# The end of attention and the start of the experts: the last two token tiles written out, their row scatters mixed

## The diff under test

Tiles 14 and 15 leave the loop and are written out. Tile 15 gets probability buffers of its own (endTh, endTl), converted in two halves, its readout goes to bank 0, its router to bank 6 with buffers of its own; its probabilities are transposed while tile 14 is still being read out, and tile 14's router moves behind tile 15's readout. VectorE mixes the inverse root of tile 15 (ten steps in place of thirteen) with tile 14's choice of experts, whose steps become functions of their own. GpSimd sends four scatters of tile 14, four of tile 15, and then one of each in turn; each expert list's first load waits for the scatters of both tiles. In the part left out, the counts of the waits follow (LANDED = 48 in place of 32, for one more scatter on each semaphore), `choose` is split without a change of its steps, and `rank`, `place_first` use bank 6 for tile 15.

```diff
@@ -241,8 +245,9 @@
         SUMX = SUMM[:, :, :].rearrange("p b d -> p (b d)")
-        rh = f16(SUMX, 0, (KC, P))
-        rl = f16(SUMX, KC * P // 2, (KC, P))
+        rh = [f16(SUMX, 0, (KC, P)), f16(HT, 1024, (KC, P))]
+        rl = [f16(SUMX, KC * P // 2, (KC, P)), f16(HT, 1280, (KC, P))]
+        endTh, endTl = f16(HT, 0, (KEYC, P)), f16(HT, 512, (KEYC, P))
@@ -547,12 +552,13 @@
-            def scatter_rows(t):
+            def scatter_rows(t, columns=range(TOPK)):
                 pool.wait_ge(s_pos, t + 1)
-                for c in reversed(range(TOPK)):
+                for w in columns:
+                    c = TOPK - 1 - w
                     pool.indirect_dma_start(d_row, bass.IndirectOffsetOnAxis(ap=POS[:, t % ZN, c:c + 1], axis=0),
-                                            ZR[:, t % ZN, :], None).then_inc(s_ids[t % ZN] if t < NT - 1 else s_add[TOPK - 1 - c], 16)
+                                            ZR[:, t % ZN, :], None).then_inc(s_ids[t % ZN] if t < NT - 2 else s_add[w], 16)
@@ -561,8 +567,13 @@
             pool.iota(PADS[:, :, C_ID].bitcast(I32), pattern=[[P, 1 + SPARES]], base=NTOK, channel_multiplier=1).then_inc(s_pd, 1)
-            for t in range(10, NT):
+            for t in range(10, NT - 2):
                 scatter_rows(t)
+            scatter_rows(NT - 2, range(4))
+            scatter_rows(NT - 1, range(4))
+            for w in range(4, TOPK):
+                scatter_rows(NT - 2, (w,))
+                scatter_rows(NT - 1, (w,))
@@ -754,9 +765,15 @@
+            def last_probs_hi(n):
+                act.wait_ge(s_pt, NT + n)
+                act.activation(endTh[:, 4 * n:4 * n + 4, :], PS[:, 4 + n, :].rearrange("p (c n) -> p c n", n=P), ACT.Copy, scale=P_S)\
+                    .then_inc(s_pth, 1)
+
             def router_hi(t):
+                last = t == NT - 1
                 act.wait_ge(s_rt, t + 1)
-                act.activation(rh, PS[:, 7, :].rearrange("p (k n) -> p k n", n=P), ACT.Copy, scale=H_S).then_inc(s_rhi, 1)
+                act.activation(rh[last], PS[:, 7 - last, :].rearrange("p (k n) -> p k n", n=P), ACT.Copy, scale=H_S).then_inc(s_rhi, 1)
@@ -773,9 +790,8 @@
             exp_tile(0)
-            for t in range(NT + 1):
-                if t < NT:
-                    probs_hi(t)
+            for t in range(NT - 1):
+                probs_hi(t)
                 if t + QA < NT:
@@ -783,10 +799,14 @@
                     router_hi(t - 1)
-                if t + 1 < NT:
-                    exp_tile(t + 1)
+                exp_tile(t + 1)
                 if t:
                     router_exp(t - 1)
+            for n in range(2):
+                last_probs_hi(n)
+            for t in range(NT - 2, NT):
+                router_hi(t)
+                router_exp(t)
@@ -1248,17 +1268,28 @@
-            def readout_add(t):
+            def last_probs_lo(n):
+                dve.wait_ge(s_pth, NT + n)
+                v.scalar_tensor_tensor(endTl[:, 4 * n:4 * n + 4, :], PS[:, 4 + n, :].rearrange("p (c n) -> p c n", n=P), P_S,
+                                       endTh[:, 4 * n:4 * n + 4, :], ALU.mult, ALU.subtract).then_inc(s_ptl, 1)
+
+            def readout_scale(t):
                 p, b = t % 2, t // TT
...
                 v.tensor_tensor(attn[:, p, 4:5], attn[:, p, 3:4], valid[:, b:b + 1], ALU.mult).then_inc(s_rv, 1)
+
+            def readout_sum(t, bank=6):
+                dve.wait_ge(s_rv, t + 1)
+                dve.wait_ge(s_rd, t + 1)
+                v.scalar_tensor_tensor(xt(t), PS[:, bank, :], attn[:, t % 2, 4:5], xt(t), ALU.mult, ALU.add).then_inc(s_xr, 1)
+
+            def readout_add(t):
+                readout_scale(t)
                 if t:
                     place_first(t - 1)
-                dve.wait_ge(s_rv, t + 1)
-                dve.wait_ge(s_rd, t + 1)
-                v.scalar_tensor_tensor(xt(t), PS[:, 6, :], attn[:, p, 4:5], xt(t), ALU.mult, ALU.add).then_inc(s_xr, 1)
+                readout_sum(t)
@@ -1266,34 +1297,56 @@
             def router_lo(t):
+                last = t == NT - 1
                 dve.wait_ge(s_rhi, t + 1)
-                v.scalar_tensor_tensor(rl, PS[:, 7, :].rearrange("p (k n) -> p k n", n=P), H_S, rh, ALU.mult, ALU.subtract)\
+                v.scalar_tensor_tensor(rl[last], PS[:, 7 - last, :].rearrange("p (k n) -> p k n", n=P), H_S, rh[last], ALU.mult, ALU.subtract)\
                     .then_inc(s_rlo, 1)
...
@@ -1354,8 +1405,83 @@
                     ffn_add(B - 1, range(t, t + 1))
-            place_first(NT - 1)
-            place(NT - 1)
+
+            def root_start(n):
+
+                steps = (ROUNDS + NT) * NEWTON + n * SHORT
+                var, half, y, work = (nw[:, i, n:n + 1] for i in range(4))
+                dve.wait_ge(s_mv, ROUNDS * TT + stats + (n + 1))
+                v.tensor_scalar(var, mv[:, n, 1:2], EPS, None, ALU.add).then_inc(s_nw, 1)
+                v.tensor_scalar(half, mv[:, n, 1:2], EPS, -0.5, ALU.add, ALU.mult).then_inc(s_nw, 1)
+                dve.wait_ge(s_nw, steps + 1)
+                v.tensor_scalar(work.bitcast(I32), var.bitcast(I32), 1, None, ALU.logical_shift_right).then_inc(s_nw, 1)
+                dve.wait_ge(s_nw, steps + 3)
+                v.tensor_scalar(y.bitcast(I32), work.bitcast(I32), -1, MAGIC, ALU.mult, ALU.add).then_inc(s_nw, 1)
+
+            def root_square(n, i):
+                half, y, work = (nw[:, j, n:n + 1] for j in range(1, 4))
+                dve.wait_ge(s_nw, (ROUNDS + NT) * NEWTON + n * SHORT + (4 + 2 * i))
+                v.scalar_tensor_tensor(work, y, half, y, ALU.mult, ALU.mult).then_inc(s_nw, 1)
+
+            def root_refine(n, i):
+                y, work = (nw[:, j, n:n + 1] for j in range(2, 4))
+                dve.wait_ge(s_nw, (ROUNDS + NT) * NEWTON + n * SHORT + (5 + 2 * i))
+                v.scalar_tensor_tensor(y, work, 1.5, y, ALU.add, ALU.mult).then_inc(s_nw, 1)
+
+            def last_stats(n, tile):
+                v.bn_stats(st[:, n, :], xt(tile)).then_inc(s_bn, 1)
+
+            def last_moments(n):
+                dve.wait_ge(s_bn, ROUNDS * TT + stats + (n + 1))
+                v.bn_aggr(mv[:, n, :], st[:, n, :]).then_inc(s_mv, 1)
+
+            def last_normalise(n, tile):
+                dve.wait_ge(s_ids[tile % ZN], scatters_of(tile))
+                dve.wait_ge(s_nw, (ROUNDS + NT) * NEWTON + (n + 1) * SHORT)
+                tile_normalise(ZR[:, tile % ZN, 0:D], tile, n).then_inc(s_nr, 1)
+
+            a, b = NT - 2, NT - 1
+            last_probs_lo(0)
+            readout_scale(a)
+            place_first(a - 1)
+            place(a - 1)
+            readout_sum(a)
+            last_probs_lo(1)
+            dve.wait_ge(s_xr, a + 1)
+            last_stats(0, a)
+            last_moments(0)
+            root_start(0)
+            for i in range(3):
+                root_square(0, i)
+                root_refine(0, i)
+            last_normalise(0, a)
+            readout_scale(b)
+            readout_sum(b, 0)
+            dve.wait_ge(s_xr, b + 1)
+            last_stats(1, b)
+            router_lo(a)
+            last_moments(1)
+            root_start(1)
+            logits_scale(a)
+            root_square(1, 0)
+            top8(a)
+            root_refine(1, 0)
+            top8_replace(a)
+            root_square(1, 1)
+            select(a)
+            root_refine(1, 1)
+            root_square(1, 2)
+            selected_sum(a)
+            root_refine(1, 2)
+            selected_inverse(a)
+            last_normalise(1, b)
+            routing_weights(a)
+            place_first(a)
+            place(a)
+            router_lo(b)
+            choose(b)
+            place_first(b)
+            place(b)
@@ -1660,20 +1786,22 @@
                     pe.wait_ge(s_qlo, t + 2)
-                wait(pe, s_rk, t)
-                transpose_tile(ZR[:, t % ZN, 0:D], s_rt)
+                if t < NT - 1:
+                    wait(pe, s_rk, t)
+                transpose_tile(ZR[:, t % ZN, 0:D], s_rt, 7 - (t == NT - 1))
             def logits(t):
+                last = t == NT - 1
                 pe.wait_ge(s_rlo, t + 1)
                 for k in range(KC):
-                    last = three(PS[:, 7, 0:NE], rh[:, k, :], rl[:, k, :], gkh[:, k, :], gkl[:, k, :], k == 0, k == KC - 1)
-                last.then_inc(s_lg, 1)
+                    done = three(PS[:, 7 - last, 0:NE], rh[last][:, k, :], rl[last][:, k, :], gkh[:, k, :], gkl[:, k, :], k == 0, k == KC - 1)
+                done.then_inc(s_lg, 1)
...
                 pe.wait_ge(s_ss, t + 1)
-                out = PS[:, 7, NE:2 * NE]
+                out = PS[:, 7 - (t == NT - 1), NE:2 * NE]
                 mm(out, tri[:, 0, :], SEL[:, :], start=True, stop=False)
@@ -1687,8 +1815,9 @@
                 b = t // TT
+                bank, hi, lo = (6, pTh, pTl) if t < NT - 1 else (0, endTh, endTl)
                 for c in chunks:
```

(88 more changed lines are left out.)

## What the kernel has to compute

```python
x = x + _L0_xattn_ref(_layernorm(x), ctx_2048, ...)          # mixer
x = x + _L0_ffn_ref(_layernorm(x), ...)                      # Hadamard FFN
# masked attention on the context, 2048 tokens in 16 tiles of 128, 1024 keys, D = 512
h = _layernorm(x)
scores = jnp.where(mask, jnp.einsum('bsd,bmd->bsm', h, ctx) / sqrt(D), -1e30)
x = x + jnp.einsum('bsm,bmd->bsd', softmax(scores), ctx)
# mixture of experts: 8 of 32 experts for each token
h = _layernorm(x)
w, chosen = top_k(softmax(h @ gate_kernel), 8);  w = w / w.sum(-1, keepdims=True)
# rows sorted by expert; silu(h @ gate_proj) * (h @ up_proj) @ down_proj, weighted, added per token
```

## Baseline

| | |
|---|---|
| time, median of 3 runs | 1490.92 us (1490.09 to 1492.52) |
| span of the profiled execution | 1455.9 us |
| TensorE busy | 1382.7 us (95%) |
| VectorE, ScalarE, GpSimd busy | 1028.7, 505.4, 383.1 us |
| chain that ended last, by engine | PE 78%, DVE 10%, DMA 4%, issue 3% |
| stretch 804 to 817 us: TensorE busy, granted clock | 8.62 us, 0.92 |
| 817 to 824 us | 6.93 us, 0.66 |
| 824 to 844 us | 2.72 us, 0.61 |
| 844 to 851 us | 5.40 us, 0.50 |
| 862 to 900 us | 38.00 us, 1.00 |

### One profiled run, no edit

One profiled execution on the slowest core, in us unless ns is written; L12 is line 12 of the kernel. 1 busy time (PEld: TensorE's weight loads), 2 busy tenths in 40 slices (PEclk: granted clock), 3 DMA queues, 4 the chain that ended last, 5 costly groups with the idle time before them and its releaser, 6 DMA issues.

```text
span 1455.9 us, 27004 instructions
## 1 busy us (share of the span) xinstructions
PE 1382.7 (95%) x7525; PEld 753.4 (52%) x7526; DVE 1028.7 (71%) x2472; ACT 505.4 (35%) x915; POOL 383.1 (26%) x313
## 2 busy tenths in 40 slices
PE   4899999999999999999999579999999999999997
PEld 2344444444444444455555246666665666666664
DVE  7879856975896656688887646666666666666664
ACT  0454544434334443432222123333333333333332
POOL 1000000000000000015656633434343344344443
PEclk9899999999999999999999779999999999999999
DMA  9975776767666678738668777999999889999785
GB/s 373 379 289 189 254 254 221 242 205 228 209 220 220 223 258 289 259 134 317 248 253 304 282 211 206 243 225 263 234 255 234 217 227 233 237 226 224 155 153 87
DMA packets 132696, 345.04 MB, mean 237 GB/s; under 512 B 15008, under 2 KB 19616, under 8 KB 125728
## 3 DMA queue, kind: packets, MB, share of 16 engines
q1 hardware_dynamic: 73488, 206.72, 42.1%
q0 software_dynamic: 34640, 85.74, 25.6%
q10 hardware_dynamic: 24512, 51.89, 11.0%
HBM read 192.68 MB, written 151.62 MB: 236 GB/s over the span
## 4 chain that ended last, share of the span: by engine, by line
PE 78%; DVE 10%; DMA 4%; issue 3%; ACT 1%; ACTq 1%; SPq 1%; POOL 1%; DVEq 0%; POOLq 0%
PE PS L1508 21%; PE PS L1510 20%; PE PS L1509 20%; PE PS L1740 5%; PE PS L1768 2%; PE PS L1769 2%; DMA CST<-in_kv 2%; PE PS L1757 1%; PE PS L1758 1%; DMA split_experts<-HT 1%; PE PS L1651 1%; ACTq L100 1%; DMA X<-in_x 1%; PE PS L1685 1%; DVE HT L1059 1%
## 5 line engine op out<-in xcount | busy, mean ns | idle before, releaser
L576 POOL DMA_INDIRECT out<-BIG,EX x159 | 247.2, 1555 | 356.3 <-issue 177.2
L1508 PE MATMUL PS<-BIG 128*128 (+1 forms) x795 | 268.9, 338 | 5.4 <-DVE BIG L1409 3.7
L1509 PE MATMUL PS<-BIG 128*128 (+1 forms) x795 | 269.1, 338 | 0.0
L1510 PE MATMUL PS<-BIG 128*128 (+1 forms) x795 | 269.1, 338 | 0.0
L1508 PE MATMUL PS<-HT,BIG 128*128 128x512 f16 (+1 forms) x512 | 194.1, 379 | 3.6 <-DVE HT L1043 1.4
L1509 PE MATMUL PS<-HT,BIG 128*128 128x512 f16 (+1 forms) x512 | 194.0, 379 | 0.0
L1510 PE MATMUL PS<-HT,BIG 128*128 128x512 f16 (+1 forms) x512 | 194.0, 379 | 0.0
L554 POOL DMA_INDIRECT rows_by_expert<-HT,POS x128 | 124.3, 971 | 103.4 <-DVE POS L1306 69.0
L1508 PE MATMUL PS<-BIG,EX 128*128 128x512 f16 (+1 forms) x384 | 147.1, 383 | 3.0 <-DVE EX L1248 3.0
L1509 PE MATMUL PS<-BIG,EX 128*128 128x512 f16 (+1 forms) x384 | 147.1, 383 | 0.0
L1510 PE MATMUL PS<-BIG,EX 128*128 128x512 f16 (+1 forms) x384 | 147.0, 383 | 0.0
(11 more groups left out here) (244 smaller groups left out, 2236.9 us busy)
## 6 DMA issues: line engine op xcount, KB each, us to landing
BIG<-rows_by_expert ACTq DMA_DIRECT2D x159, 280.0 KB, 5.6
HT<-in_experts SPq DMA_DIRECT2D x64, 640.0 KB, 4.7
BIG<-split_experts SPq DMA_DIRECT2D x32, 1152.0 KB
split_experts<-HT SPq DMA_DIRECT2D x96, 320.0 KB, 2.2
CST<-in_kv SPq DMA_DIRECT2D x64, 256.0 KB, 4.8
split_context<-RT SPq DMA_DIRECT2D x64, 256.0 KB, 4.7
BIG<-split_context SPq DMA_DIRECT2D x7, 2048.0 KB, 12.2
rows_by_expert<-X SPq DMA_DIRECT2D x32, 280.0 KB, 7.6
```

The source lines that it names most:

```text
L576: pool.indirect_dma_start(a_out, bass.IndirectOffsetOnAxis(ap=IDY[:, u % V:u % V + 1], axis=0), yt[u % V], None, compute_op=ALU.add).then_ ...
L1508: mm(out, lh, rh, start=first, stop=False)
L1509: mm(out, lh, rl, start=False, stop=False)
L1510: return mm(out, ll, rh, start=False, stop=last_group)
```

## Expected

The hand-over from attention to the experts, not a busy engine, was taken as the bound. Earlier row numbers and tile 15's earlier scatters sum to 7.5 to 8 us: 1490.9 - 7.9 = 1483.0 us, range 1480.0 to 1486.5.

## Measured

New time over old: 0.9978, so close to no change.

The kernel after took 1489.42 us (median of 20 runs, 1483.00 to 1491.41), the kernel before 1491.44 us (median of 20, 1489.32 to 1499.30). The ratio is 0.9978, 95% interval 0.9968 to 0.9988: a gain of 3.3 us (1.8 to 4.8; the two medians lie 2.0 us apart) where 7.9 were forecast. The direction held; the time lies above the range.

A forecast was written before the change was run, and what follows sets the result against it.

The forecast's parts named there:

- The readout of tile 15 ends 5 to 6 us earlier.: TensorE, attention's end: with own buffers and bank, tile 15's probabilities are copied during tile 14's readout; its readout ends 5 to 6 us earlier.
- Tile 14's places come 3 us earlier.: VectorE: tile 14's router interleaved with tile 15's normalisation, so tile 14's row numbers come at about 823, 3 us earlier.
- Tile 15's places come 7.5 us earlier, its first scatter 8.1.: VectorE and GpSimd: tile 15's row numbers at 828, 7.5 us earlier; its first scatter at 828.5 against 836.63, 8.1 earlier.
- the first write of pad rows: Pad rows, like the table, hang on tile 15's selection and were to move with it by some 7.5 us.
- Four scatters of the other tile ahead in place of eight: GpSimd: tile 15's first scatter follows four of tile 14, not eight: 823.4 + 4 x 1.27 = 828.5 us.
- The expert stage behind is shifted whole.: Experts, behind the hand-over from attention: the stage is otherwise shifted whole, with 7.5 to 8 us off the path.
- The sixth list gains 5 to 6 us and isn't what ends last.: The sixth expert list, now behind tile 14's scatters, gains only 5 to 6 us, but isn't what ends last.
- TensorE stays at half clock for several expert tiles (the strongest way to be slower).: Expert start: TensorE, thinned out earlier, stays at half clock, costing more than the 8 us gained: about 1495 us; slower 0.03.

## Looking back

### Why the gain was less than half of the forecast

The forecast was 1483.0 us, 7.5 to 8 us off the path between attention and the experts: tile 14's row numbers 3 us earlier, tile 15's 7.5, tile 15's first scatter 8.1, and the expert stage behind shifted whole. Measured were 1489.42 us and a ratio of 0.9978 (0.9968 to 0.9988), which is 3.3 us.

**The main cause: some hand-overs between engines are held until 2 to 4 us behind the last scatter of a burst, and that last scatter did not move.** The sixteen scatters of the last two tiles stand back to back on GpSimd from tile 14's places on, one every 1.27 us (the places are the row numbers in the experts' lists). Counted from tile 13's logits (the start of VectorE's row that scales them, before any row that the change moves), the last starts at 37.25 us before and 37.30 after. TensorE got its first expert tile 5.15 us earlier (35.69 to 30.54), but ScalarE's copy of the second one only 2.35 us earlier (43.36 to 41.01): before, it started directly when TensorE's transposes were done; after, TensorE was done some 3 us ahead of it, and it started 3.71 us behind the last scatter. With ScalarE's copy moved ahead of two loads it still started 3.69 us behind the last scatter. What the early start had won beyond that point was given back there: 5.15 - 2.35 = 2.8 us.

Two experiments bear this out. With the scatters put back into the old order, all of tile 14 before all of tile 15, tile 15's first scatter started 5.1 us later than in the changed kernel (28.39 against 23.25) and the last at the same 37.31; the first hidden transposes came only 0.7 us later (44.56 against 43.83; the tables were read in another form). With the scatters of tiles 0 to 13 held back until the next tile's logits were done, VectorE took up these logits within 0.04 us of TensorE's end, and the hold moved to its row of the score maximum, which now began 2.24 to 2.45 us behind the last scatter of a tile in eight of eleven waits.

Point by point:

- *The readout of tile 15 ends 5 to 6 us earlier.* It held, nearly: 13.97 to 9.48, 4.5 us. With the own probability buffers TensorE's idle time ahead of it fell from 3.04 to 0.48 us; the rest is tile 14's router transposes, which no longer stand in the middle of it.
- *Tile 14's places come 3 us earlier.* **This step failed: 17.69 and 17.70.** TensorE did end tile 14's logits earlier (853.74, 12.2 us after tile 13's, where VectorE took them up at 14.30 before). But VectorE took them up only at 14.85, after a wait of 2.54 us which the profile puts down to none of the core's engines ("remote"), 2.36 us after tile 13's last scatter was issued. The forecast let a signal arrive as soon as the engine before had finished, as it did in the trace that it was read from.
- *Tile 15's places come 7.5 us earlier, its first scatter 8.1.* Mis-sized by about these 3 us: 4.8 and 5.1; the first write of pad rows, forecast with them, started 4.9 us earlier (28.60 to 23.73). Four scatters of the other tile ahead in place of eight work as forecast, 4 x 1.27 us. But the forecast read that tile 15's first scatter waited before only for tile 14's eight: tile 15's places came just 1.1 us ahead of it (835.54 and 836.63), so without earlier places the order could win no more than that.
- *The expert stage behind is shifted whole.* It has the same length (589.61 and 589.79 us from first to last hidden transposes), but the step failed at its start, where the first tiles follow the scatters by no fixed distance: the first scatter's 5.1 us became 2.3 us at the first hidden transposes.
- *The sixth list gains 5 to 6 us and isn't what ends last.* Its last scatter started only 2.5 us earlier (34.70 to 32.19), again 3 us short. The six loads on ScalarE's queue, which stand ahead of the copy, began 5.0 us earlier (31.76 to 26.78) but were all issued 1.7 us later (39.02 to 40.76): steps between them took 0.70 us in the chain, where 0.03 to 0.04 us are seen in other stretches. But the time isn't the loads' own, since the copy moved ahead of two of them started no earlier.
- *TensorE stays at half clock for several expert tiles (the strongest way to be slower).* It did not come: the granted clock is 0.66 from 880 to 890 us and 1.00 from 890 to 900, with the first hidden transposes at 885.38, so TensorE worked at its upper level, 2.4 GHz, from 890 us at the latest.

Which half gave the gain: with the written-out tiles alone (scatters in the old order) the stretch to the first hidden transposes fell by 3.3 us, within kernels that read their tables alike. The mixed order alone gave 1.2 us by one origin and none by another, since GpSimd stood idle for 4.78 us until tile 15's places came, and its last scatter went out 2.7 us later. With both, and ScalarE's order changed as well, the stretch was 1.6 us shorter than with the written-out tiles alone; how much of that is the mixing isn't separated.

Left open: why the waits end 2 to 4 us behind GpSimd's last scatter, and which signals are held. Not all are: tile 15's logits came in the middle of the burst, and VectorE took them up 0.03 us after TensorE's end. For VectorE the held-back scatters show that the hold goes with them; for ScalarE's copy it is a reading of positions: in none of the eleven traces does it start less than 3.30 us behind the last scatter, and in the four kernels where the profile names no engine for its wait it starts 3.30 to 4.73 us behind. No kernel without scatters was tried. Holding the scatters back by a tile brought no time: the hold met another hand-over, and the last scatter went out 7 us later.

Open as well is how much the last stretch gained. The trace of the kernel before is one without these holds; in two traces of it at the pace of the timed runs, with other table reads, the copy started at 45.06 and 44.79 and the first hidden transposes at 47.87 and 47.61. The totals of the experiments carry 69 to 103 us of table reads, so only the stretch speaks, and with the slowest form even that didn't separate the kernels.

### What to carry to other kernels

Before an early start is credited to the end, find the last event of the same burst, here the last of sixteen scatters, and see what follows it at a fixed distance: a reordering that advances the first and leaves the last may win only the slack between the two. When a hand-over between engines is to come earlier, see first in the trace whether its wait ends with the producer's last instruction; a wait that no engine ends won't shrink with the producer. Compare the span of the traced execution with the timed runs before the sum is built on its rows.

### What the runs showed of the hardware beyond that

- The traced execution of before spans 1455.9 us, its timed runs took 1487.89 to 1499.30. The difference lies in attention: tile 14's logits come at 822.60 us against 856.40 in after and 855.67 in before traced again, with 12.1 to 13.4 us for each of tiles 1 to 13 against 15.0 to 16.3. In that execution VectorE took up the logits within 0.04 us of the end of TensorE's matmuls; in after it takes up those of tiles 1 to 14 2.36 to 2.84 us behind the issue of the previous tile's last scatter, up to 3.65 us after TensorE's end. Why one execution was free of it isn't known.
- While scatters go out, steps of ScalarE's queue that take 0.03 to 0.04 us elsewhere took 0.70 us (874.55 to 882 us after), but not in every such stretch: with the copy moved ahead of the loads, steps from 875.2 to 876.5 us took 0.03 to 0.04 with scatters going out. In eight of the traces such slow steps, on ScalarE's or SyncE's queue, stand in the chain while the last scatters go out, and end 2.8 to 4.3 us behind the start of the last one.
- The Trainium skill (Perfetto Trace Analysis, section "DMA Instruction — SWDGE (GPSIMD)") says that the profile's end of a DMA issued by GpSimd is the end of writing its descriptors, not of moving its data. The trace agrees: GpSimd's row lasts 0.97 us, the scatter's landing in the chain of before 3.25 us; GpSimd's rows alone don't tell when a list is complete.
- The Trainium skill (SBUF — State Buffer, section "Who interferes with whom") says that VectorE can keep GpSimd from writing descriptors. The trace shows no sign of it in this stretch: the scatters of after start every 1.27 to 1.28 us both where VectorE is busy for 6.42 of 8 us and where it works for 1.38 of 10; whether any of VectorE's rows there was of a kind that can do it isn't shown. Busy time by windows, after: stretch, length, then PE, PEld, DVE, ACT, POOL, clock, DMA share, GB/s.

```profile
862.00:870.00 8.00, 1.10 (x9) 0.56 (x9) 6.42 (x37) 0.32 (x1) 5.92 (x7) 0.50 0.70 258
870.00:880.00 10.00, 6.11 (x24) 3.38 (x24) 1.38 (x2) 0.00 (x0) 7.68 (x8) 0.58 1.01 347
```

- How a table is read into registers can be dear: reading it as 16-bit halves, or with bounds asserted at run time, made the expert stage 77 and 99 us longer (666.73 and 689.0 against 589.61) with nothing else changed.
